# Dispatched rows as two planes of 16-bit halves, loaded by a transposing transfer

## What was changed

The normed rows go to a buffer `h2` of four tiles, from which TensorE turns them for the router. ScalarE splits each tile into a plane of all low 16-bit halves and one of all high halves, in `X`, and GpSimd dispatches those, as 32-bit integers. In the loop a transposing transfer brings both planes of a block in, turned, and VectorE joins the halves into `xT`. TensorE's turns of the rows, and the bank between, are gone. VectorE's second norm waits until the group before has been split and turned.

```diff
         iota_n = part(NT)
         bias_bc = part(E)
+        h2 = part(GT * C).rearrange("p (i c) -> p i c", i=GT)
         stats = part(NT * 6).rearrange("p (i k) -> p i k", i=NT)
...
         part = shared_part(tok_buf, NT * C // 2)
         R = 4
-        xg = part(R * C).rearrange("p (s c) -> p s c", s=R)
+        x_halves = part(R * C).bitcast(u16).rearrange("p (s q n) -> p s q n", s=R, q=2 * KC)
         xT = part(2 * C).rearrange("p (s k n) -> p s k n", s=2, k=KC)
...
             def load_rows(c, col):
-                sp.dma_start(xg[:, c, :], pair_rows[bass.DynSlice(col, P, E), 0:C]).then_inc(x_loaded[c], 16)
+                sp.dma_start_transpose(x_halves[:, c], pair_rows[bass.DynSlice(col, P, E), 0:C].bitcast(u16)).then_inc(x_loaded[c], 16)
...
                     n = R * turn + c
                     if not last:
-                        sp.wait_ge(x_turned, n + 1)
+                        sp.wait_ge(xT_joined, n + 1)
                         load_rows(c, cols[c + R])
                     if first(n):
+                        await_read(sp, ("su", B - 1, NG - 1, len(SC) - 1))
                         load_records(c, cols[c])
...
                     t, k = n // TOPK, n % TOPK
                     pool.wait_ge(recs_ready, t // GT + 1)
+                    pool.wait_ge(split_ready, (t // GT + 1) * GT)
                     nc.gpsimd.indirect_dma_start(
-                        out=pair_rows, out_offset=bass.IndirectOffsetOnAxis(ap=rows_i[:, t, k:k + 1], axis=0),
-                        in_=XH[:, t, :], in_offset=None).then_inc(dispatched, 16)
+                        out=pair_rows.bitcast(i32), out_offset=bass.IndirectOffsetOnAxis(ap=rows_i[:, t, k:k + 1], axis=0),
+                        in_=XH[:, t, :].bitcast(i32), in_offset=None).then_inc(dispatched, 16)
...
                 nc.scalar.activation(score_cols[:, t:t + GT, :], ps[:, 0:GT * E].rearrange("p (i e) -> p i e", i=GT),
                                      ACT.Sigmoid).then_inc(free(key), 1)
+
+            def split(b, g):
+
+                for i in range(GT):
+                    t = b * TB + g * GT + i
+                    act_e.wait_ge(h2_ready, t + 1)
+                    nc.scalar.activation(X[:, t, :].bitcast(u16).rearrange("p (h c) -> p h c", h=2),
+                                         h2[:, i, :].bitcast(u16).rearrange("p (c h) -> p h c", h=2),
+                                         ACT.Copy).then_inc(split_ready, 1)
...
             turned(0, 0)
             scores(0, 0)
+            split(0, 0)
             for i in range(GT - 1):
                 tile(1, i)
             turned(0, 1)
             scores(0, 1)
+            split(0, 1)
...
             scores(1, 0)
+            split(1, 0)
             hidden(0, 0)
             load_sigmoid()
             turned(1, 1)
             scores(1, 1)
+            split(1, 1)
...
                                                   in1=rows[:, b, 2, :], op0=ALU.subtract, op1=ALU.mult)
                 link(last)
+                if b or g:
+                    dve.wait_ge(split_ready, b * TB + g * GT)
+                    for k in range(KC):
+                        await_computed(dve, ("h2T", b, 0, k) if g else ("h2T", b - 1, NG - 1, k))
                 for i in range(g * GT, (g + 1) * GT):
                     t = b * TB + i
-                    V.scalar_tensor_tensor(out=X[:, t, :], in0=X[:, t, :], scalar=rstd2[:, t:t + 1],
+                    V.scalar_tensor_tensor(out=h2[:, i % GT, :], in0=X[:, t, :], scalar=rstd2[:, t:t + 1],
                                            in1=rows[:, b, 1, :], op0=ALU.mult, op1=ALU.add).then_inc(h2_ready, 1)
...
-            def copy_x(c, n):
-                dve.wait_ge(x_turned, n + 1)
+            def join_x(s, c, n, turn):
+                dve.wait_ge(x_loaded[s], 16 * (turn + 1))
                 if not isinstance(n, int) or n >= 2:
                     dve.wait_ge(gu_done, n - 1)
-                V.tensor_copy(xT[:, c % 2], banks[0][:, 0:C].rearrange("p (k n) -> p k n", k=KC)).then_inc(xT_copied, 1)
+                V.tensor_copy(xT[:, c % 2].bitcast(u16).rearrange("p k (n h) -> p h k n", h=2),
+                              x_halves[:, s].rearrange("p (h k) n -> p h k n", h=2)).then_inc(xT_joined, 1)
...
             for c in range(2):
-                copy_x(c, c)
+                join_x(c, c, c, 0)
             multiply(0, 0)
...
                     n = R * turn + c
                     if not last or c + 2 < R:
-                        copy_x(c, n + 2)
+                        join_x((c + 2) % R, c, n + 2, turn + (c + 2) // R)
                     if not last or c + 1 < R:
...
                     pe.wait_ge(h2_ready, b * TB + g * GT + i + 1)
                     for k in range(KC):
-                        last = turn(of(keys[k])[:, i * P:(i + 1) * P], X[:, b * TB + g * GT + i, k * P:(k + 1) * P])
+                        last = turn(of(keys[k])[:, i * P:(i + 1) * P], h2[:, i, k * P:(k + 1) * P])
                         if i == GT - 1:
...
-            def turn_x(s, n, turn):
-
-                pe.wait_ge(x_loaded[s], 16 * (turn + 1))
-                wait(pe, xT_copied, n)
-                for k in range(KC):
-                    last = nc.tensor.transpose(banks[0][:, k * P:(k + 1) * P], xg[:, s, k * P:(k + 1) * P], ident[:, :])
-                last.then_inc(x_turned, 1)
-
             def gate_and_up(c, n, e):
-                pe.wait_ge(xT_copied, n + 1)
+                pe.wait_ge(xT_joined, n + 1)
                 for k in range(KC):
...
             experts = load_values(pe, PE, 0, 0, 0)
             for c in range(2):
-                turn_x(c, c, 0)
-            for c in range(2):
                 gate_and_up(c, c, experts[c])
...
                 for c in range(R):
                     n = R * turn + c
-                    if not last or c + 2 < R:
-                        turn_x((c + 2) % R, n + 2, turn + (c + 2) // R)
                     turn_act(c, n)
```

More of the change, by code:

```diff
@@ L14, in build_block @@
     from contextlib import ExitStack
-    f32, i32, u32, bf16 = mybir.dt.float32, mybir.dt.int32, mybir.dt.uint32, mybir.dt.bfloat16
+    f32, i32, u32, bf16, u16 = mybir.dt.float32, mybir.dt.int32, mybir.dt.uint32, mybir.dt.bfloat16, mybir.dt.uint16
     ALU, ACT, AX = mybir.AluOpType, mybir.ActivationFunctionType, mybir.AxisListType
@@ L195, in build_block @@
             sem(n) for n in ("csB_ready", "gated_projection_ready", "keys_values_used"))
-        var2_ready, rstd2_ready, h2_ready = (sem(n) for n in ("var2_ready", "rstd2_ready", "h2_ready"))
+        var2_ready, rstd2_ready, h2_ready, split_ready = (
+            sem(n) for n in ("var2_ready", "rstd2_ready", "h2_ready", "halves_ready"))
         x1_stored = [sem(f"x1_stored{g}") for g in range(NT // GT)]
@@ L209, in build_block @@
         scattered = [sem(f"scattered{s}") for s in range(R)]
-        x_turned, xT_copied, gu_done, silu_done, act_done, act_turned, aT_copied, y_done, y_scaled = (
-            sem(n) for n in ("x_turned", "xT_copied", "gate_up_done", "silu_done", "act_done", "act_turned", "aT_copied", "y_done", "y_scaled"))
+        xT_joined, gu_done, silu_done, act_done, act_turned, aT_copied, y_done, y_scaled = (
+            sem(n) for n in ("xT_joined", "gate_up_done", "silu_done", "act_done", "act_turned", "aT_copied", "y_done", "y_scaled"))
         OT = 2
```

## The computation

```python
h = _layernorm(x) * (1 + ca) + sa            # x: (2, 1024, 256) float32
x = x + ga * _L0_attn_ref(h, ...)            # linear attention, 8 heads of 32
h = _layernorm(x) * (1 + cb) + sb
x = x + gb * _L0_ffn_ref(h, ...)
...
# _L0_ffn_ref: 2048 tokens, E = 32 experts, TOPK = 6 of them for each token
scores = sigmoid(xf @ w_router)
...
g = jnp.einsum('th,ehm->etm', xf, gate_w)    # h = 256, m = 176
u = jnp.einsum('th,ehm->etm', xf, up_w)
eo = jnp.einsum('etm,emh->eth', silu(g) * u, down_w)
routed = jnp.einsum('te,eth->th', combine, eo)
shared = silu(xf @ sh_gate_w) * (xf @ sh_up_w) @ sh_down_w
```

## The kernel as it stood

| what | before |
|---|---|
| median of 3 runs | 539.05 us (536.96 to 539.61) |
| the profiled execution's own time | 539.94 us |
| its span | 538.2 us |
| TensorE matmul busy | 461.0 us (86%) |
| TensorE weight load busy | 319.3 us (59%) |
| VectorE busy | 236.2 us (44%) |
| ScalarE busy | 174.5 us (32%) |
| GpSimd busy | 287.0 us (53%) |
| matmul busy, of 240 to 270 us | 29.96 us |
| matmul busy, of 270 to 400 us | 128.41 us |
| matmul busy, of 400 to 500 us | 97.63 us |

### One profiled run, no edit

How to read it: one execution, slowest core, us unless ns; L and a number is a source line. 1 busy time by engine, 2 the same in 40 slices (tenths; PEclk the granted TensorE clock), 3 DMA queues, 4 the chain that set the end, 5 groups by cost and what they waited for, 6 DMA issues and landing times.

```text
span 538.2 us, 9502 instructions
## 1 busy us (share of the span) xinstructions
PE 461.0 (86%) x1994; PEld 319.3 (59%) x1995; DVE 236.2 (44%) x982; ACT 174.5 (32%) x429; POOL 287.0 (53%) x257
## 2 busy tenths in 40 slices
PE   4899889889899999079999999999999999998500
PEld 4454755448455665057767677777777777776300
DVE  1934569437873621023343444333433433332147
ACT  2222232212223112014444444444444444443200
POOL 1400710775777777504556556666565656565622
PEclk9999898798889999669999999999999999999855
DMA  7999820333468899339766775676567576675386
GB/s 280 363 345 343 304 80 2 110 122 114 155 190 285 294 316 337 129 86 241 105 104 102 106 116 89 110 115 106 98 97 120 93 113 103 107 115 80 39 264 223
DMA packets 94402, 87.45 MB, mean 162 GB/s; under 512 B 22602, under 2 KB 88620, under 8 KB 94381
## 3 DMA queue, kind: packets, MB, share of 16 engines
q1 hardware_dynamic: 72492, 56.78, 36.1%
q0 software_dynamic: 19584, 28.33, 28.9%
q10 hardware_dynamic: 2304, 2.10, 1.1%
HBM read 45.23 MB, written 42.99 MB: 164 GB/s over the span
## 4 chain that ended last, share of the span: by engine, by line
PE 56%; POOL 14%; DMA 13%; issue 8%; DVE 6%; ACT 1%; SPq 1%; POOLq 0%; DVEq 0%; ACTq 0%
PE bank L1443 19%; PE bank L1458 13%; POOL pair_rows L573 12%; DMA token_sums<-tok_buf,dest 10%; PE bank L1260 6%; PE bank L1436 4%; PE bank L1451 3%; PE bank L1246 3%; PE bank L1162 2%; PE bank L1298 2%; DVE XH L1155 1%; DMA XH<-in_L_attn_x 1%; PE bank L1216 1%; PE bank L1279 1%; DVE gate_up L1154 1%
## 5 line engine op out<-in xcount | busy, mean ns | idle before, releaser
L600 POOL DMA_INDIRECT token_sums<-tok_buf,dest x104 | 162.0, 1558 | 124.0 <-DVE dest L1120 41.0
L1443 PE MATMUL bank<-gate_up,tok_buf 128*128 x416 | 143.8, 469 | 1.4 <-DVE tok_buf L1103 1.4
L573 POOL DMA_INDIRECT pair_rows<-XH,rows_i x96 | 93.6, 975 | 43.8 <-issue 28.4
L1103 DVE COPY tok_buf<-bank 128x256 f32<-128x256 f32 x104 | 44.1, 424 | 159.6 <-PE bank L1436 159.3
L1458 PE MATMUL bank<-down,tok_buf 88*128 x416 | 109.4, 386 | 0.0
L1443 PEld LDWEIGHTS bank<-gate_up,tok_buf 128*128 128x128 f32 x416 | 80.1, 194 | 31.8 <-issue 4.8
L1458 PEld LDWEIGHTS bank<-down,tok_buf 88*128 88x128 f32 x416 | 70.7, 190 | 7.7 <-issue 0.2
L786 ACT ACTIVATE tok_buf<-bank,tok_buf 128x256 f32<-128x256 f32 x104 | 49.2, 473 | 67.7 <-PE bank L1458 39.5
L771 ACT ACTIVATE tok_buf<-bank 128x176 f32<-128x176 f32 x104 | 32.9, 317 | 83.9 <-PE bank L1443 83.8
L1436 PEld LDWEIGHTS bank<-ident,tok_buf 128*128 128x128 f32 x208 | 27.6, 143 | 51.6 <-issue 25.7
L1436 PE MATMUL bank<-ident,tok_buf 128*128 128x128 f32 x208 | 41.4, 282 | 19.4 <-DMA tok_buf<-pair_rows 15.8
(11 more groups left out here) (152 smaller groups left out, 443.4 us busy)
## 6 DMA issues: line engine op xcount, KB each, us to landing
tok_buf<-pair_rows SPq DMA_DIRECT2D x104, 128.0 KB
gate_up<-in_L_ffn_gate_w SPq DMA_DIRECT2D x8, 704.0 KB, 8.6
gate_up<-in_L_ffn_up_w SPq DMA_DIRECT2D x8, 704.0 KB, 8.5
down<-in_L_ffn_down_w SPq DMA_DIRECT2D x2, 2816.0 KB
pair_rows<-sh_rows SPq DMA_DIRECT2D x1, 5120.0 KB, 18.9
gate_up<-token_sums SPq DMA_DIRECT2D x16, 256.0 KB, 6.0
XH<-in_L_attn_x SPq DMA_DIRECT2D x4, 512.0 KB, 10.0
token_sums<-sh_rows SPq DMA_DIRECT2D x1, 2048.0 KB, 10.5
```

What stands on the lines that cost most here:

```text
L573: nc.gpsimd.indirect_dma_start(out=pair_rows, out_offset=bass.IndirectOffsetOnAxis(ap=rows_i[:, t, k:k + 1], axis=0), in_=XH[:, t, :], in_ ...
L600: nc.gpsimd.indirect_dma_start(out=token_sums[c % 2], out_offset=bass.IndirectOffsetOnAxis(ap=dest[:, c:c + 1], axis=0), in_=yw[:, c, :], ...
L1103: V.tensor_copy(xT[:, c % 2], banks[0][:, 0:C].rearrange("p (k n) -> p k n", k=KC)).then_inc(xT_copied, 1)
L1443: last = mm(banks[1 + c % 2][:, 0:M2], xT[:, c % 2, k, :], gate_up[:, bass.ds(e * (KC * M2) + k * M2, M2)], start=k == 0, stop=k == KC - 1)
```

## Expected

The prediction took TensorE (2.49 us a block) and the accumulating scatter (2.53 us) to bound the loop. It summed 539 us before the change, 26 in the loop and 4 ahead of it to 569 us, range 523 to 680 us.

## Measured

The edit cost 2.0% of the run time.

The changed kernel takes 550.42 us (median of 10 runs, 548.68 to 552.73) against 539.87 us for the kernel before in the same series. The ratio is 1.0199, with a 95% interval of 1.0166 to 1.0233: 10.6 us slower.

A forecast was written before the change was run, and what follows sets the result against it.

The forecast's parts named there:

- Slower, since the transposing load is dear: Whole kernel: the transposing load's engine time outweighs TensorE's saved turns; 569 us, chance of slower by over 0.5% 0.61.
- The loop's term: Loop over 104 blocks: transposing load at twice its present engine time, period 2.85 us against 2.6, +26 us.
- What limits the loop: Loop: TensorE sets the pace in the later part, 2.49 us a block, the accumulating scatter in the earlier, 2.53.
- The scatter stops TensorE's gain: Loop: of some 0.3 us a block from TensorE's saved turns, the scatter leaves about 0.1, 10 us in all.
- Longer landings: Loop: the scatter's landings get longer, as the DMA engines come near saturation at about 2.3 us a block.
- Splits, 4 us ahead of the loop: Before the loop: 16 ScalarE splits of 0.65 us each; the first batch's two groups delay the chain by about 4 us.

## Looking back

### Why the direction was right and the size was wrong

The change made the kernel slower, 550.4 us against 539.9, because the transposing load costs more than TensorE's turns did. With that one load made a plain one, and all else of the change kept, the kernel took 535.5 us: the load costs 15 us, and the rest of the change gains some 4 (2 to 6 by the ratios of two measurements).

- **Slower, since the transposing load is dear: right.** The forecast was 569 us, made of 26 us in the loop and 4 ahead of it. Measured were 10.6 us in all: 13.2 us more from the first scatter to the last, after a first scatter that came 1.9 us earlier.
- **The loop's term, a period of 2.85 us from a transposing load of twice the plain one's engine time: this is the step that was mis-sized.** The period came to 2.63 us. In the trace a block's 512 row packets of 256 bytes take 18.7 ns each, 0.60 us of all 16 engines, where 128 packets of 1024 bytes took 61 ns each, 0.49 us. Rows and records together went from 24.6 to 33.8% of the engines, and the scatter's median landing from 4.0 to 4.3 us. The engines were not near full: the two queues took 75% together from 400 to 480 us. The sum in the prediction was also a little low, twice 0.63 and 1.11 us being 2.37 and not 2.3, and no row led from that sum to 2.85.
- **What limits the loop: a limit was missed.** The prediction weighed TensorE and the scatter, and did not ask what SyncE pays for an issue. A transposing issue takes 1.20 us, a plain one 0.33 us. With the load of the register values and the records, SyncE needs 10.2 to 10.7 us for a turn of four blocks, and in 170 us of the loop it waited 0.3 us, where it waited 59 us before. When the scatter's wait was loosened with two more tensors of sums, SyncE still issued the last row load at 495.4 us, against 495.5, with its queue as the chain, and the kernel took 544.2 us. When SyncE was loaded with plain issues to a turn of 12.5 us, the kernel took 591.8 us at landings of 4.0 us. A saturated SyncE sets the pace by itself.
- **The scatter stops TensorE's gain: right, and it stops more of it than forecast.** With the plain load TensorE has no turns to do, and a block takes 2.53 us against 2.56. That is a gain of 0.03 us where the prediction put about 0.1, and far less than the 0.2 to 0.3 us that TensorE no longer spends. And putting two turns a block back into the changed kernel left it at 550.7 us.
- **Longer landings: right in kind.** Plain loads in packets of the transposing load's size and number gave 538.1 us at landings of 4.0 us, so small packets are at most 2 to 3 us of the 15. With the records loaded in the first turn only, SyncE had 51 us of 170 to wait, and a transposing load still cost 16 us over a plain one, 575.1 against 559.1 us, with median landings of 4.6 and 4.4 us. Some 5 of the 16 us fell before block 12, where SyncE hardly waited, and 10 after it. So turning in the DMA engines lengthens landings beyond what small packets do.
- **Splits, 4 us ahead of the loop: wrong.** Each takes 618 ns, close to the 0.65 estimated, but the last dispatching transfer left at 222.9 us, against 224.0.

What stays open is how the 15 us divide between SyncE and the landings in the changed kernel itself. Some 5 of them are there at block 12. SyncE never waited from 226 to 280 us, and the chain of waits around 250 us goes through its issues and a record load that took 6.0 us to land. From block 12 to 100 another 9 us are lost, and there both limits lie near 2.6 us a block: the chain goes through the landings and SyncE has no slack. With the scatter's wait loosened SyncE alone held that pace. With the records loaded once, SyncE had time and the landings alone cost 10 us in that stretch, though in a loop that added to the same token rows again and again. So each seems enough for the loss by itself, and no run took both away and kept the transposing load. What in the DMA engines makes a turned transfer dearer than its packets isn't known from these runs.

The Trainium skill, "DMA: Bandwidth & Descriptors", section "Rules for kernel authors", says that spreading transfers over issuing engines "only saves sequencer issue time". Here that time was a limit: SyncE waited 0.3 us in 170. No run moved a load to another engine. The section "Latency and other measured facts" of the same page of the Trainium skill gives 261 GB/s for a transposing transfer with a non-contiguous middle dimension, and some 350 to 400 GB/s for a contiguous one. By the packet times above, 128 KB in 0.60 us is 218 GB/s beside the scatter's traffic, and that figure stands for this loop.

### What to carry to other kernels

Price a new kind of transfer three times: in the DMA engines, in the landing of the others beside it, and in the issuing engine's own turn. That engine is not counted as busy in the profile, so add up its issues, register loads and waits for one turn and compare with the loop's pace: here 10.2 to 10.7 us stood against the 4 x 2.53 = 10.1 of the loop with plain loads. When two limits are level, taking one away shows little of its cost, and work saved on a third engine, here TensorE, is worth nothing.

### What the runs showed of the hardware

- A transposing transfer of 128 rows of 1 KB took SyncE 1.19 to 2.35 us to issue, 1.20 us in the median, against 0.33 us for a plain one of the same size. Four pieces of 256 bytes a row raised a plain issue only to 0.37 us.
- Its packets are 512 of 256 bytes, 18.7 ns each on the mean, against 128 of 1024 bytes at 61 ns. Plain loads in pieces of 256 bytes took 17.9 ns a packet.
- Beside transposing loads the indirect adds landed in 4.2 to 4.3 us in the median, in three kernels. Beside plain loads, whole, in pieces or halved, they landed in 4.0 us, in five kernels.
- A load of eight register values on SyncE took 1.7 to 2.0 us, as much as five or six plain transfers' issues.
- In the kernel that used the first turn's records again, so that its indirect adds hit the same token rows from turn to turn, they landed in 4.4 us in the median with plain loads beside them, against 4.0 us for the ordinary ones, and the kernel took 559.1 us against 535.5. It also left out the later record loads, and no run repeats the targets alone.
